# An opening of its own for the first batch of an attention and spiking-MLP layer

## The diff under test

The opening no longer walks the steps of `interval`; each engine gets a list of its own for it.

- The reciprocal root of the first variance is taken by ScalarE (a square root) and VectorE (a reciprocal and one correction step) instead of GpSimd. The first load comes in two halves, and the rotary tables are loaded ahead of the MLP's weights.
- Transposes, projection units and expansions use the four score banks and `fc_bank`; the third and fourth units rotate into buffers that lie over the probability buffers.
- The low parts of the MLP's weights are made in six pieces between GpSimd's sums.
- The opening contracts six of its eight items. The last two are contracted in interval 0 beside the values, as in all later intervals. The spikes of these items also move into interval 0, and the opening only adds the bias to the residual of the sequence's other half.

```diff
-        norm_bank, first_norm_bank = pair[0][:, 0, :], pair[1][:, 0, :]
-        bias_bank = pair[0][:, 0, 0:D]
+        norm_bank = pair[0][:, 0, :]
+
+
+        halves = [(pair[i][:, 0, :], pair[i][:, 1, :]) for i in range(2)]
+        first_xT_bank = halves[0] + halves[1]
+        first_qk_bank = (fc_bank, halves[0], halves[1], fc_bank)
+        first_fc_bank = halves[0]
+        first_norm_bank, bias_bank = pair[1][:, 0, :], pair[1][:, 1, 0:D]
+        first_rot = rot + [over(f"first_rot{i}", [P, 2, G], F32, probs_at + (24 + 8 * i) * KB) for i in range(2)]
+        first_rot_b = rot_b + [over(f"first_rot_b{i}", [P, 2, G], F32, probs_at + (28 + 8 * i) * KB) for i in range(2)]
...
-            sp.dma_start(xn[:, :, :], rows(x, 0)).then_inc(x_in, 16)
+            sp.dma_start(xn[:, 0:4, :], rows(x, 0)[:, 0:4, :]).then_inc(x_half, 16)
+            sp.dma_start(xn[:, 4:8, :], rows(x, 0)[:, 4:8, :]).then_inc(x_in, 16)
...
+            def opening():
+                for u in range(4):
+                    store_planes(0, 0, u, first_rot_b)
+                load_x(0, 1)
+                alone(sp, shift_used, 1)
+                store_shift(0, shift_out)
+                for s in planes_out:
+                    alone(sp, s, 4 * 16)
+                alone(sp, shift_out, NG * 16)
+                sp.wait_ge(cleared, 4)
+                load_ring(-1, 0, 0, None)
+                load_rs(0, 0, 0, False, False, half=1)
+                for a in range(2):
+                    store_acc(0, 0, 0, a, False, half=1)
+
+            def interval(b, att, last, more, norm, final=False, again=False, x_at=None, half=None):
...
+            def low_fc():
+                pool.wait_ge(w_hi[2], 1)
+                for k in range(KD):
+                    pool.tensor_tensor(wfc_lo[:, k, :], wfc_in[:, k, :], wfc_hi[:, k, :].bitcast(F32), ALU.subtract
+                                       ).then_inc(w_lo[2], 1)
+
+            def low_proj(part):
+                pool.wait_ge(w_hi[3], 1)
+                at = slice(2 * part, 2 * part + 2)
+                pool.tensor_tensor(wproj_lo[:, at, :], wproj_in[:, at, :], wproj_hi[:, at, :].bitcast(F32), ALU.subtract
...
+            def opening():
+                low_fc()
+                low_proj(0)
+                low_proj(1)
+                sum_qk(0, 0, first_rot, first_rot_b)
+                low_proj(2)
+                sum_qk(0, 1, first_rot, first_rot_b)
+                low_proj(3)
+                sum_qk(0, 2, first_rot, first_rot_b)
+                sum_qk(0, 3, first_rot, first_rot_b)
+                for i in range(NFT):
+                    h_low(0, i)
+                root(1)
+                pool.wait_ge(bias_done, 1)
+                for a in range(2):
+                    add_bias(0, 0, a, False)
+
...
+            def first_rectify(i):
+
+                if i < 4 and i % 2 == 0:
+                    act.wait_ge(plane_lo, i // 2 + 1)
+                    act.wait_ge(sq_done, i // 2 + 1)
+                elif i < 4:
+                    act.wait_ge(planes_out[i // 2], 2 * 16)
+                else:
+                    act.wait_ge(proj_done, i - HB + 1)
+                act.wait_ge(fc_ps, i + 1)
+                act.activation(h_sq[i % HB][:, :], first_fc_bank[i % 2], ACT.Relu).then_inc(relu_done, 1)
...
+            def root_of_variance():
+                act.wait_ge(var_done, 1)
+                act.activation(mean_gap[:, :], var[:, :], ACT.Sqrt).then_inc(sqrt_done, 1)
+
+            def opening():
+                high_weight(0)
+                root_of_variance()
+                for n in range(4):
+                    high_xT(0, n, first_xT_bank)
+                high_weight(2)
+                high_weight(3)
+                plane_qk(0, 0, first_rot)
+                square_qk(0, 0, 0, first_rot)
+                plane_qk(0, 1, first_rot)
+                square_qk(0, 1, 0, first_rot)
+                first_rectify(0)
+                first_rectify(1)
+                plane_qk(0, 2, first_rot)
+                square_qk(0, 2, 0, first_rot)
+                plane_qk(0, 3, first_rot)
+                square_qk(0, 3, 0, first_rot)
+                high_weight(1)
+                for i in range(2, NFT):
+                    first_rectify(i)
+
...
+            def first_root():
+
+                dve.wait_ge(sqrt_done, 1)
+                dve.reciprocal(rstd[:, :], mean_gap[:, :]).then_inc(root_step, 1)
+                dve.wait_ge(root_step, 1)
+                dve.tensor_tensor(mean_gap[:, :], rstd[:, :], rstd[:, :], ALU.mult).then_inc(root_step, 1)
+                dve.wait_ge(root_step, 2)
+                dve.tensor_tensor(mean_gap[:, :], mean_gap[:, :], var[:, :], ALU.mult).then_inc(root_step, 1)
+                dve.wait_ge(root_step, 3)
+                dve.tensor_scalar(mean_gap[:, :], mean_gap[:, :], -0.5, 1.5, ALU.mult, ALU.add).then_inc(root_step, 1)
+                dve.wait_ge(root_step, 4)
+                dve.tensor_tensor(rstd[:, :], rstd[:, :], mean_gap[:, :], ALU.mult).then_inc(rstd_done, 1)
+
             def normalise(xb, t):
...
+            def opening():
+                first_statistics()
+                variance(0)
+                small_constants()
+                first_root()
+                for t in range(NT):
+                    normalise(0, t)
+                low_weight(0)
+                for n in range(4):
+                    low_xT(0, n, first_xT_bank)
+                replicate_bias()
+                dve.memset(pv_bank, 0.0).then_inc(cleared, 1)
+                dve.wait_ge(table_in, 16)
+                dve.wait_ge(consts_done, 2)
+                first_rotate(0, 0)
+                first_rotate(0, 1)
+                first_rotate(1, 0)
+                first_rotate(1, 1)
+                low_qk(0, 0, first_rot, first_rot_b)
+                first_rotate(2, 0)
+                first_rotate(2, 1)
+                low_qk(0, 1, first_rot, first_rot_b)
+                first_rotate(3, 0)
+                first_rotate(3, 1)
+                low_qk(0, 2, first_rot, first_rot_b)
+                activate_h(0, 0)
+                activate_h(0, 1)
+                low_qk(0, 3, first_rot, first_rot_b)
+                bound(0, first_norm_bank)
+                activate_h(0, 2)
+                low_weight(1)
+                activate_h(0, 3)
+                whole_bias()
+                activate_h(0, 4)
+                take_y(ITEMS_OF_GROUP, 0)
+                activate_h(0, 5)
+                for t in range(4):
+                    statistics(1, t)
+                activate_h(0, 6)
+                for t in range(4, NT):
+                    statistics(1, t)
+                activate_h(0, 7)
+                variance(1)
+                for t in range(NT):
+                    normalise(1, t)
+                for a in range(2):
+                    alone(dve, rs_biased, a + 1)
+                    dve.sem_inc(acc_done, 1)
+
+            def interval(b, att, last, more, norm, final=False, again=False):
...
-                        if not bare:
-                            spikes(halves_before(b, again) - 1, added, a, s, biased)
-                        elif s == STEPS:
-                            alone(dve, rs_biased, biased)
-                            dve.sem_inc(acc_done, 1)
...
+            def first_query_key(u, turn):
+
+                if turn:
+                    pe.wait_ge(qk_turn, u + 1)
+                else:
+                    pe.wait_ge(xT_lo_done, 4 if u // 2 else 2)
+                    if u == 3:
+                        pe.wait_ge(rot_done, 1)
...
+            def first_turn(t):
+
+                k, turn = t // 2, t % 2
+                if k == 0:
+                    expand_together(0, 0, 0, turn, False, opens=True)
+                else:
+                    expand_and_contract(0, 0, k + 1, k - 1, turn, None, 0 if k > 1 else None, False, opens=True)
...
+            def opening():
+                for n in range(4):
+                    pe.wait_ge(xn_done, 4 * (n // KD) + 4)
+                    for t in range(4):
+                        ins = pe.transpose(first_xT_bank[n][:, t * P:(t + 1) * P],
+                                           xn[:, 4 * (n // KD) + t, n % KD * P:(n % KD + 1) * P], ident)
+                    ins.then_inc(xT_ps, 1)
+                pe.wait_ge(w_lo[0], 1)
+                for u in range(4):
+                    for turn in range(2):
+                        first_query_key(u, turn)
+                pe.wait_ge(w_lo[2], 2)
+                first_turn(0)
+                first_turn(1)
+                norms(0, first_norm_bank)
+                pe.wait_ge(w_lo[3], 4)
+                for t in range(2, 6):
+                    first_turn(t)
+                pe.wait_ge(wo_in, 16)
+                pe.wait_ge(bias_rep, KD)
+                split_product(bias_bank, [(bv_rep[:, k, :], wo_sb[:, k, :]) for k in range(KD)]).then_inc(bias_ps, 1)
+                for t in range(6, 2 * NFT - 2):
```

(117 more changed lines are left out.)

139 lines of the change are left out of this document (67 added, 72 removed).

## The program it belongs to

```python
xn = layernorm(x)                                   # no gain, no bias
Q, K, V = xn @ Wq.T + bq, xn @ Wk.T + bk, xn @ Wv.T + bv
Q, K = rope(Q), rope(K)                             # 16 heads of 16
attn = (softmax(causal(Q @ K.T / 4)) @ V) @ Wo.T + bo
y = square(relu(xn @ W_fc.T)) @ W_proj.T            # 256 -> 1024 -> 256
spikes = (number of spikes in 5 steps of mem = 0.9 * mem + y - reset) / 5
out = x + attn + spikes
```

## The kernel as it stood

| what | before |
| --- | --- |
| time, median of 3 runs | 2240.79 us |
| the profiled execution's own time | 2238.26 us |
| span of the profiled execution | 2236.5 us |
| TensorE (PE) busy | 2107.6 us, 94% |
| ScalarE (ACT) busy | 1448.7 us, 65% |
| VectorE (DVE) busy | 1399.5 us, 63% |
| GpSimd (POOL) busy | 1122.2 us, 50% |
| mean granted TensorE clock | 0.988 |

### Profiler output for the unedited kernel

How to read it: one execution, slowest core, us unless ns; L and a number is a source line. 1 busy time by engine, 2 the same in 40 slices (tenths; PEclk the granted TensorE clock), 3 DMA queues, 4 the chain that set the end, 5 groups by cost and what they waited for, 6 DMA issues and landing times.

```text
span 2236.5 us, 67671 instructions
## 1 busy us (share of the span) xinstructions
PE 2107.6 (94%) x25492; PEld 1511.9 (68%) x25492; DVE 1399.5 (63%) x2134; ACT 1448.7 (65%) x1673; POOL 1122.2 (50%) x1074
## 2 busy tenths in 40 slices
PE   2789999999999999999999999999999999999995
PEld 2657677676767767676776767667676776767653
DVE  5555576684757658576665856667585766857543
ACT  2276766667676666767667676676767666676662
POOL 3445454463645546354564635546464544646341
PEclk9899999999999999999999999999999999999998
DMA  3354453635445363544536455453645536354442
GB/s 127 106 157 112 134 161 92 184 109 162 119 133 169 89 195 102 153 136 116 182 88 188 120 139 150 103 184 95 185 112 137 161 92 185 109 163 119 115 111 69
DMA packets 169850, 299.97 MB, mean 134 GB/s; under 512 B 25088, under 2 KB 114944, under 8 KB 157184
## 3 DMA queue, kind: packets, MB, share of 16 engines
q1 hardware_dynamic: 169600, 296.10, 46.7%
HBM read 174.89 MB, written 103.28 MB: 124 GB/s over the span
## 4 chain that ended last, share of the span: by engine, by line
PE 64%; issue 10%; POOL 8%; DMA 6%; DVE 5%; ACT 3%; SPq 1%; POOLq 0%; DVEq 0%; ACTq 0%
PE pair L1369 17%; PE pair L1174 13%; PE pair L1183 10%; PE pair L1352 10%; PE pair L1152 6%; PE pair L1114 5%; DMA recip_rows<-recip_dram 5%; POOL probs L664 4%; ACT probs L758 3%; PE pair L1166 3%; POOL h_lo L656 2%; POOL rs L641 1%; DMA recip_dram<-denom 1%; DVE rs L982 1%; ACT h_sq L750 1%
## 5 line engine op out<-in xcount | busy, mean ns | idle before, releaser
L758 ACT ACTIVATE probs<-pair 128x1024 f32<-128x1024 f32 x1152 | 1146.3, 1029 | 566.5 <-PE pair L1352 565.6
L656 POOL TENSOR_TENSOR h_lo<-h_sq,h_hi 128x512 fp32r<-128x512 f32 x256 | 396.7, 1549 | 456.8 <-DVE h_hi L962 456.5
L1183 PE MATMUL pair<-wproj_hi,h_hi 64*128 64x256 f32 x2048 | 586.2, 286 | 0.1
L664 POOL TENSOR_SCALAR_AFFINE_SELECT probs<-probs 128x512 f32<-128x512 f32 x512 | 394.0, 787 | 376.6 <-ACT probs L758 374.5
L1174 PE MATMUL pair<-xT_hi,wfc_hi 64*128 64x256 f32 x2048 | 548.3, 287 | 27.6 <-DVE y_sb L989 8.2
L1183 PE MATMUL pair<-wproj_hi,h_lo 64*128 64x256 f32 x2048 | 573.1, 280 | 0.0
L1183 PE MATMUL pair<-wproj_lo,h_hi 64*128 64x256 f32 x2048 | 572.6, 280 | 0.0
L1369 PE MATMUL pair<-probs,v_sb 128*17 128x512 f32 (+3 forms) x6144 | 549.9, 489 | 13.0 <-POOL probs L664 12.1
L1174 PE MATMUL pair<-xT_lo,wfc_hi 64*128 64x256 f32 x2048 | 536.8, 280 | 0.0
L1174 PE MATMUL pair<-xT_hi,wfc_lo 64*128 64x256 f32 x2048 | 536.2, 280 | 0.0
L1352 PE MATMUL pair<-q_ring,k_ring 64*128 64x512 f32 (+3 forms) x3072 | 449.6, 359 | 18.3 <-ACT probs L758 15.4
(11 more groups left out here) (89 smaller groups left out, 2886.9 us busy)
## 6 DMA issues: line engine op xcount, KB each, us to landing
q_ring<-qk_dram SPq DMA_DIRECT2D x384, 128.0 KB
k_ring<-qk_dram SPq DMA_DIRECT2D x384, 128.0 KB
qk_dram<-planes SPq DMA_DIRECT2D x64, 512.0 KB, 2.8
qk_dram<-rot_b SPq DMA_DIRECT2D x64, 512.0 KB, 3.7
xn<-in_x SPq DMA_DIRECT2D x17, 1024.0 KB, 5.7
rs<-in_x SPq DMA_DIRECT2D x64, 256.0 KB, 3.0
acc_dram<-rs SPq DMA_DIRECT2D x64, 256.0 KB, 4.6
attn<-numer SPq DMA_DIRECT2D x256, 64.0 KB, 2.4
```

The source lines that it names most:

```text
L656: pool.tensor_tensor(h_lo[i % HB][:, :], h_sq[i % HB][:, :], h_hi[i % HB][:, :].bitcast(F32), ALU.subtract).then_inc(h_lo_done, 1)
L664: ins = pool.affine_select(view, view, [[0, 4], [1, P]], ALU.is_ge, 0.0, base=0, channel_multiplier=-1)
L758: act.activation(probs[BUFFER[n]][:, 2 * pr:2 * pr + 2, :], pair[m % NSLOT][:, :, :], ACT.Exp, scale=SCALE).then_inc(exp_done, 1)
L1183: return pe.matmul(proj_bank[:, t * D:(t + 1) * D], h[rows, a * T2 + t * P:a * T2 + (t + 1) * P], w[rows, f, :], start=i % ITEMS_OF_GROUP ...
```

## On the chip

New time over old: 0.983, so faster.

The changed kernel takes 2202.68 us (median of 4 runs, 2198.70 to 2202.99) against 2239.36 us before (4 runs); the ratio is 0.983, 95% interval 0.9819 to 0.9842, so it is faster by 36.7 us. The forecast was 2212 us. The profiled execution took 2198.7 us, its span 2196.9 us. Run a second time beside the kernel before, the changed kernel took 2202.86 us against 2237.71, which is 34.9 us less.

A forecast was written before the change was run, and what follows sets the result against it. TensorE was taken to bound the kernel, with latency deciding the opening. A gain of 35 us less 3 and 3 us given back made 29 us, so 2240.8 - 29 = 2212 us, range 2200 to 2223.

The forecast's parts named there:

- the opening: Stretch before the first attention score product, bound by latency: scores were to start near 70 us, 35 us earlier.
- the give-back: Time the first attention interval was to lose again: 3 us for two contractions plus 3 us for late transposes and masks.
- The first wait: TensorE's 27.2 us opening wait for normalised input: first projection near 18 us instead of 31.5, a gain of 13 us.
- Projections back to back: In the opening, with banks for each unit, projections were to run without waits between them and end near 31 us.
- a new wait of about 8 us for the planes: Opening: planes pass GpSimd and VectorE in order, fourth square near 43 us, TensorE idle about 8 us before the norms.
- 3 us for the two contractions: The last two contractions, moved beside the first attention interval's values, were to lengthen it by one item's time, about 3 us.
- 3 us for late transposes and masks: First attention interval: VectorE gets deferred spikes and starts the second batch's root and normalisation late; 3 us allowed.

## Review

### Why the direction and the opening were right, and the give-back wrong

The main cause is the earlier end of the opening: attention's first score product moved from 105.25 to 69.48 us, 35.8 us, and the kernel gained 36.7 us (34.9 when both kernels were timed once more). The change is worth what it cuts from the opening, because next to nothing of it was paid back later. The forecast of 2212 us had the opening nearly exact, 35 us, and took off 6 us for a give-back that did not come.

**The first wait, forecast 13 us: right.** rstd was expected near 12.5 us and the first transposes near 14; they came at 11.73 and 13.29, against 21.5 and 27.22 before. With the root alone put back on GpSimd the first transposes came at 23.42 us and the first score 10.0 us later. The other 3.8 us are the normalisation itself: before, its eight tiles took 6.83 us, beside a subtraction of 4.50 us over the MLP's weights that GpSimd had begun 0.07 us earlier; in the changed kernel and with the root alone put back, where those low weights are made later, they took 2.67 us. The trace of the kernel before has nearly all of the loss in one tile (shortest, median and longest of the eight, in ns):

```profile
L857 DVE TENSOR_SCALAR xn<-xn,mean,rstd x8: 400/402/4572, 21.5 to 28.0; 128x256 f32<-128x256 f32 x8
```

The Trainium skill, in "SBUF — State Buffer", section "Who interferes with whom", states that a VectorE instruction in one of its two-port modes, which a tensor_scalar can enter, contends with GpSimd: whichever issues first has the shared pair of ports for its whole instruction, and the other is blocked. The trace agrees: the long tile is the first, from 21.53 to 26.10 us, and the subtraction ended at 25.96 us. No run here moved the subtraction alone.

**Projections back to back, but a new wait of about 8 us for the planes: right.** The projections ended at 29.9 us (forecast 31), so TensorE waited 10.2 us for the fourth square, which ended at 43.2 us (forecast 43): the sums pass through GpSimd one after another, up to 3.40 us each, between the cuts of the low weights. It then started slow, as forecast: the granted clock was 0.77 from 30 to 45 us and 0.89 from 45 to 60. Scores were forecast near 70 us and came at 69.48. The banks carry more than their waits: with the two old projection banks alone put back the first score came 8.7 us later, and with the old rotation buffers and VectorE's old order as well 17.0 us, since TensorE then waits between units and ran part of them at 1.2 GHz (granted clock 0.71 in the worst stretch); about half of either delay is idle time and half slower products. If they add up, root 10.0, banks with buffers and order 17.0 and contractions 5.9 us make 32.9 of the 35.8 us; no run took the remaining 2.9 apart, and the normalisation's 3.8 us are of that size.

**Given back, 3 us for the two contractions and 3 us for late transposes and masks: the step that failed.** For two contractions moved into the first attention interval the forecast added the time of one item, about 3 us. Measured, that interval took 143.94 us from the first score to the next transposes, against 144.05 before. At its start TensorE waits for ScalarE's exponentials, one of 1.03 us after another; with the contractions there, those waits fall from 2.9 to 1.0 us, and the clock granted in the first 13 us rises from 0.87 to 1.00. This is measured with the two contractions put back into the opening, with the read-out of their sums: the interval then took 145.98 us, and the kernel 2208.8 us against 2202.9. The seventh exponential comes 0.7 us later with the contractions than without, but the eighth 0.8 us earlier, as without them TensorE ran at 1.2 GHz between the two. So beside the values the two contractions cost nothing on balance, and in the opening they cost 5.9 us.

That the interval is not longer at all is in part luck. The kernel before has a second stretch at the low clock about 55 us into the interval, and the changed kernel has none; in the kernel with the contractions put back this stretch goes with 1.3 of the 2.0 us. With the old banks, buffers and order put back, the changed interval has such a stretch as well and took 145.4 us, 1.3 us more than before. What decides that stretch stays open, and even with it the give-back is far from 6 us.

The other 3 us, for late transposes and masks, did not come either. VectorE is busy 6.7 us more in that interval, with the deferred spikes, but TensorE's waits for it are the same, 3.6 us, and so is its wait for GpSimd's masks, 0.9 us. The second batch's normalisation began at 75.80 us and its transposes at 82.67, 13.2 us after the first score; before, they came 12.7 us after it. Without the 6 us of give-back the forecast would have been 2206 us.

### What to carry to other kernels

Work at the seam of a pipeline costs by where it stands: alone in an opening it costs its full time, and in an interval that starts by waiting for another engine it may cost next to nothing, so look for the waits of the receiving interval before a give-back is added. When a pass is bound by latency, free banks and buffers are worth more than the waits between units that they take away, since the waits also lower TensorE's clock. Undo the parts one by one and read the landmark they act on (here the first score), which the trace shows finer than the total time.

### What was not expected of the hardware

- Waits of some 2 to 3 us in all at the start of an otherwise full interval went with a granted clock of 0.87 over 13 us, in both kernels without the contractions there; filled with other products, the same stretch ran at 1.00, in all five profiles with them.
- Moving the root to ScalarE costs a table load ahead of the square root and another ahead of the first exponential, 1.28 us each: exponentials began 1.90 us after the first score, against 0.63 us with the root on GpSimd. Of this, 0.5 us shows in the length of the first attention interval (143.94 against 143.40 us). "ScalarE: Activation LUTs" of the Trainium skill, section "What ACT_TABLE_LOAD costs", states 1283 ns for the load, which the trace shows, and a drain of about 1380 ns, which it does not: the square root began 0.01 us after its load had ended, and the measurement decides.
- GpSimd's first power operation began at 16.14 to 16.90 us in every profile, after 11.5 us and more in which the profile shows nothing that it waited for.
